# Windowed attention: the key mask written into the score banks by ScalarE instead of by a mask product

## The diff under test

From the third score step on (all blocks but the first) TensorE no longer multiplies the mask into the banks. ScalarE, at step `pt n`, after its exponentials of score step n, copies a mask of 128x512 into each of the two banks; the score products of step n+1 wait for that and accumulate onto it. GpSimd builds that mask, `mask_rows`, with its other attention constants.

```diff
+        mask_rows = sb("mask_rows", [P, 2, P], BF16)
@@ GpSimd, attention_constants
+                link(pool.memset(mask_rows[:], 0.0))
+                for j in range(2):
+                    link(pool.affine_select(out=mask_rows[cols(j, WIN)], in_=mask_rows[cols(j, WIN)], compare_op=ALU.is_ge, fill=MASKED, base=WIN,
+                                            pattern=[[0, 2], [-1, P]], channel_multiplier=1))
+                    link(pool.affine_select(out=mask_rows[cols(j, WIN)], in_=mask_rows[cols(j, WIN)], compare_op=ALU.is_ge, fill=MASKED, base=-1,
+                                            pattern=[[0, 2], [1, P]], channel_multiplier=-1))
@@ ScalarE, behind the step "sc"
+                if kind == "pt" and DUOS <= arg[0] + 1 < NDUOS:
+
+                    n = arg[0]
+                    mask = mask_rows[:].rearrange("p w s -> p (w s)").unsqueeze(1).broadcast_to([P, 2, 2 * P])
+                    for i in range(2):
+                        act.wait_ge(*is_taken(f"sc{n}_{i}"))
+                        act.activation(bank(f"sc{n + 1}_{i}")[:].rearrange("p (a c) -> p a c", a=2), mask, ACT.Copy).then_inc(*makes("mask_set"))
@@ TensorE, step "sc"
-                    mask = key_mask_first if b == 0 else key_mask
                     for i in range(2):
                         wait_free(pe, f"sc{n}_{i}")
-                        mm(bank(f"sc{n}_{i}")[:], fold[:], mask[:].rearrange("p w s -> p (w s)").unsqueeze(1).broadcast_to([P, 2, 2 * P]))
+                        if b == 0:
+                            mask = key_mask_first[:].rearrange("p w s -> p (w s)").unsqueeze(1).broadcast_to([P, 2, 2 * P])
+                            mm(bank(f"sc{n}_{i}")[:], fold[:], mask)
+                        else:
+                            pe.wait_ge(*made("mask_set", 2 * (n - DUOS) + i + 1))
                     for u in range(QUAD):
```

## The computation

```python
xn = _layernorm(x)
x = x + _L1_attn_ref(xn, Wq, Wk, Wv, Wo) + _L1_ffn_ref(xn, ...)

# _L1_attn_ref: H, WIN = 16, 64, D_H = 8
offsets = jnp.arange(W) - (W - 1)
idx = jnp.arange(Lx)[:, None] + offsets[None, :]
invalid = idx < 0
k_win, v_win = jnp.take(k, clip(idx), axis=2), jnp.take(v, clip(idx), axis=2)
scores = jnp.einsum('bhld,bhlwd->bhlw', q, k_win) * D_H ** -0.5
attn = softmax(jnp.where(invalid, -jnp.inf, scores))
ctx = jnp.einsum('bhlw,bhlwd->bhld', attn, v_win)
return ctx @ Wo

# _L1_ffn_ref: a shared expert and 8 routed ones, top 2, hidden 512, silu
```

## Where the time went without the edit

| | |
|---|---|
| time, median of 3 runs | 318.83 us (316.75 to 343.42) |
| time of the profiled execution | 315.87 us |
| its span, slowest core | 314.1 us (cores 307.7 to 314.1) |
| TensorE (PE) busy | 280.4 us (89%) |
| VectorE (DVE) busy | 178.2 us (57%) |
| ScalarE (ACT) busy | 135.8 us (43%) |
| GpSimd (POOL) busy | 122.3 us (39%) |

### Its profile

How to read it: one execution, slowest core, us unless ns; L and a number is a source line. 1 busy time by engine, 2 the same in 40 slices (tenths; PEclk the granted TensorE clock), 3 DMA queues, 4 the chain that set the end, 5 groups by cost and what they waited for, 6 DMA issues and landing times. The chain is left out here.

```text
span 314.1 us, 7534 instructions; the slowest of 8 cores (307.7 to 314.1 us)
## 1 busy us (share of the span) xinstructions
PE 280.4 (89%) x2848; PEld 230.0 (73%) x2848; DVE 178.2 (57%) x429; ACT 135.8 (43%) x329; POOL 122.3 (39%) x193
## 2 busy tenths in 40 slices
PE   6699889999996788789999998999889869999995
PEld 6324555568775677678889987779769769889994
DVE  4364685975839865242332385577554544656653
ACT  2345844278471114854224231746563422434331
POOL 7259668534946332247400004324212223423320
PEclk9799999999999799959999997999999779999999
DMA  7920000000000000000000007620000000000000
GB/s 172 317 84 0 4 0 3 0 1 2 2 2 0 2 2 3 4 0 2 2 2 2 2 0 283 216 108 2 1 3 0 2 0 0 19 2 2 1 2 17
DMA packets 3074, 9.95 MB, mean 32 GB/s; under 512 B 224, under 2 KB 1760, under 8 KB 2784
## 3 DMA queue, kind: packets, MB, share of 16 engines
q1 hardware_dynamic: 3040, 9.48, 9.3%
HBM read 9.22 MB, written 0.26 MB: 30 GB/s over the span
## 5 line engine op out<-in xcount | busy, mean ns | idle before, releaser
L1546 PE MATMUL bank<-x_parts,F_parts 128*128 128x256 f32 (+1 forms) x270 | 53.4, 331 | 6.5 <-DVE hid L1496 5.8
L1546 PE MATMUL bank<-experts,hid 128*128 128x128 f32 (+1 forms) x416 | 53.0, 292 | 1.6 <-DVE hid L1388 0.8
L1546 PEld LDWEIGHTS bank<-experts,hid 128*128 128x128 f32 (+1 forms) x416 | 49.5, 203 | 3.9 <-issue 2.6
L1546 PEld LDWEIGHTS bank<-x_parts,F_parts 128*128 128x128 f32 x270 | 37.6, 192 | 13.2 <-issue 10.4
L892 POOL CAST F_parts<-mix_chain 128x512 fp32r<-128x512 f32 x12 | 7.3, 609 | 79.5 <-issue 40.8
L1124 ACT ACTIVATE act<-bank 128x512 f32<-128x512 f32 x36 | 22.0, 610 | 34.5 <-PE bank L1546 34.1
L1546 PE MATMUL bank<-ra,bk 64*128 64x128 f32 (+1 forms) x292 | 22.2, 288 | 8.5 <-ACT A_layer L946 3.5
L1496 DVE SCALAR_TENSOR_TENSOR hid<-act,bank 128x512 f32<-128x512 f32 x36 | 24.4, 681 | 4.0 <-ACT act L1124 3.6
L1546 PEld LDWEIGHTS bank<-ra,bk 64*128 64x128 f32 x292 | 19.2, 194 | 10.2 <-issue 8.1
L1117 ACT ACTIVATE bk<-bank,neg_max 128x128 f32<-128x128 f32 x64 | 17.5, 387 | 15.1 <-DVE neg_max L1478 15.1
L932 ACT ACTIVATE xd_inv<-bank 128x512 f32<-128x512 f32 (+1 forms) x12 | 7.2, 598 | 31.8 <-PE bank L1546 31.7
(11 more groups left out here) (236 smaller groups left out, 569.8 us busy)
## 6 DMA issues: line engine op xcount, KB each, us to landing
experts<-in_W SPq DMA_DIRECT2D x3, 768.0 KB, 14.0
experts<-in_F SPq DMA_DIRECT2D x1, 2304.0 KB, 9.7
mix_chain<-in_F SPq DMA_DIRECT2D x1, 1024.0 KB, 7.0
pack_proj<-in_pack_proj SPq DMA_DIRECT2D x1, 804.0 KB, 9.9
xd_inv<-in_F SPq DMA_DIRECT2D x1, 768.0 KB, 6.6
x_tile<-in_x SPq DMA_DIRECT2D x2, 256.0 KB, 3.8
mix_chain<-in_F SPq DMA_DIRECT2D x1, 512.0 KB, 4.8
pack_mix<-in_pack_mix SPq DMA_DIRECT2D x1, 485.0 KB, 7.5
```

Of the source, the lines that this page charges most:

```text
L1546: return pe.matmul(dst, lhsT, rhs, start=start, stop=stop, skip_group_check=onto)
```

## Measured

New time over old: 0.9877, so faster.

The changed kernel took 313.94 us (median of 4 runs, 313.17 to 314.37), the kernel before, beside it, 318.28 us. The ratio is 0.9877 (95% interval 0.983 to 0.9924): faster by 3.9 us, or by 2.4 to 5.4 us. One of the four executions of the kernel before, 343.42 us, fell into a slower state of the chip, and the ratios here leave such executions out. The profiled execution took 314.12 us; its slowest core, core 0, has a span of 312.4 us.

A forecast was written before the change was run, and what follows sets the result against it. TensorE was taken to bound the kernel in the second layer; 3.5 us of removed mask products less 0.9 us lost in waits gave 2.6 us gained, 318.8 to 316.2 us, range 311.8 to 320.0 us.

The forecast's parts named there:

- TensorE bounds this stretch: Second layer, 205 to 292 us: TensorE bounds the kernel, busy 78.6 of 87 us; ScalarE is busy 39.5 us.
- the writes hide: Twelve ScalarE mask writes, 0.60 us each, about 7.2 us in all, stand before TensorE wants the bank, so the wait is hidden.
- GpSimd's added constants: GpSimd's added mask building falls around 150 us, behind its present constants and far ahead of any reader, and costs nothing.
- The price of a product: Six pairs of mask products at 0.59 us a pair on TensorE: 3.5 us leave its queue.
- What is lost in a wait behind it: TensorE arrives earlier at its waits for VectorE's hidden product, 5.8 us in all; 0.5 to 1 us lost, 0.9 in the sum.
- The guessed cause: A ScalarE mask write ahead of a tanh may lengthen TensorE's wait for the hidden product; counted within 0.5 to 1 us.
- The clock: New TensorE gaps bring one or two more low-clock stretches, time about 326 us; slower by over 2% had chance 0.05.

## Review

### Why the prediction was right, and which of its terms were not

**The main cause.** Twelve mask products have left TensorE's order of work, and ScalarE's twelve writes, which took their place, run while TensorE does other work. What is compared is the second layer's attention stretch of a core (first negated maximum to the last instruction), on cores with the same number of low-clock periods, short periods in which the clock granted to TensorE is half. With one period the stretch falls from 108.5 to between 106.0 and 106.3 us, with two from 110.1 to between 107.8 and 108.0 us.

Free of such periods the gain reads 2.2 us. Core 0 of the kernel before has none, and core 1 in a repeat of the changed kernel has its only one behind the start of the seventh score step. The negated maxima of the first and the seventh score step, before:

```profile
201.43 1.29 DVE L1478 TENSOR_REDUCE neg_max<-bank 128x4 f32<-128x512 f32 x2 [3.89 <-PE bank L1546]
...
274.36 1.29 DVE L1478 TENSOR_REDUCE neg_max<-bank 128x4 f32<-128x512 f32 x2 [2.50 <-PE bank L1546]
```

The same after the change, with the window between them at a granted clock of 1.00:

```profile
203.53 1.29 DVE L1493 TENSOR_REDUCE neg_max<-bank 128x4 f32<-128x512 f32 x2 [3.41 <-PE bank L1561]
...
274.28 1.29 DVE L1493 TENSOR_REDUCE neg_max<-bank 128x4 f32<-128x512 f32 x2 [2.07 <-PE bank L1561]
...
203.50:274.50 71.00, 63.22 (x666) 58.73 (x667) 43.12 (x113) 38.24 (x99) 22.57 (x24) 1.00 0.05 20
```

That is 72.93 us before and 70.75 after: 2.18 us for the five pairs of products that lie between, 0.44 us a pair. The sixth pair brings nothing, as is shown below.

With the mask left out altogether, neither product nor write, the stretch was as after the change, 106.0 to 106.3 us with one period. With the writes made and the products kept it was that of the kernel before, 106.9 us without a period, and the ratio of the times 0.9997 (0.9962 to 1.0033). In this stretch the products are the whole gain, and the writes cost nothing that shows.

**That TensorE bounds this stretch and the writes hide: right.** The forecast was 2.6 us gained, with the writes in time. The end of the stretch moves with TensorE's products, by 2.2 us when six pairs go and by about 2.4 us when six are added, and not with the 6 us more of ScalarE. The writes take 0.594 us each (forecast 0.60) and stand ready, on core 0, 1.1 us before the score products in the tightest of the six steps and 5.2 us in the loosest; no wait of TensorE for them appears. GpSimd's added constants cost nothing that shows either: they were in the kernel with writes and products both, whose ratio is 0.9997.

**The price of a product: too high.** The prediction took a pair of mask products at its 0.59 us of busy time, 3.5 us for six pairs. The timeline of core 0 shows what a pair really occupies. Before the change, the second products of an expert, the mask pair and the scores:

```profile
237.64 1.95 PE L1546 MATMUL bank<-experts,hid 128*128 128x128 f32 x16
...
239.43 0.59 PE L1546 MATMUL bank<-key_mask,fold 128*128 128x512 bf16 x2
239.95 1.16 PE L1546 MATMUL bank<-dx_k,A_layer 32*128 32x128 f32 x16
```

After it, the same step:

```profile
243.10 1.95 PE L1561 MATMUL bank<-experts,hid 128*128 128x128 f32 x16
...
244.97 1.16 PE L1561 MATMUL bank<-dx_k,A_layer 32*128 32x128 f32 x16
```

From the start of the expert's products to the start of the scores it is 2.31 us before and 1.87 after: 0.44 us for a pair. The 0.59 us overlap the rows beside them: the pair starts 0.16 us before the expert's products end, and ends 0.07 us behind the start of the scores. Six pairs are 2.6 us, not 3.5. With each of the twelve products issued twice the stretch grew by about 2.4 us, 0.40 us a pair, which confirms that the price is smaller. The Trainium skill, "TensorE: Matmul & The Clock Gate", Part 1, gives 215.7 ns from start to start for 512 columns at full clock, by which a pair is, as an estimate, 0.43 us; the trace agrees with 0.44.

**What is lost in a wait behind it: right in kind, 0.4 us instead of 0.9.** The prediction took 0.9 us off, because TensorE, where it comes earlier, waits longer for VectorE's hidden product (the experts' hidden values behind their tanh). The loss is in one place, the last score step. Core 0 before the change, scores, next hidden products:

```profile
281.60 1.16 PE L1546 MATMUL bank<-dx_k,A_layer 32*128 32x128 f32 x16
...
282.73 0.95 PE L1546 MATMUL bank<-x_parts,F_parts 128*128 128x256 f32 x6
```

And after it, with VectorE's hidden product between them:

```profile
285.29 1.16 PE L1561 MATMUL bank<-dx_k,A_layer 32*128 32x128 f32 x16
...
286.04 0.68 DVE L1511 SCALAR_TENSOR_TENSOR hid<-act,bank 128x512 f32<-128x512 f32 x1
...
286.86 0.95 PE L1561 MATMUL bank<-x_parts,F_parts 128*128 128x256 f32 x6 [0.41 <-DVE hid L1511]
```

The hidden products follow the scores by 1.57 us instead of 1.13: this pair's 0.44 us is given back whole, because TensorE now comes before VectorE is done. The guessed cause, a mask write that delays a tanh, has no part: without any write the waits for the hidden product were the same 6.2 us. So 2.6 - 0.4 = 2.2 us, and 2.2 was measured free of low-clock periods. Two terms that were both too large, 3.5 and 0.9, gave a difference of 2.6 that was nearly right; that much of it is luck. The forecast time of 316.2 us was 2.3 us too high although the stretch gained less than forecast: its base, 318.8 us from three executions, lay 2.2 us above the 316.6 us that 31 later ones gave.

**The clock: a risk named, and a part of the first ratio.** The prediction feared one or two more low-clock periods and set 326 us for them, 7 us above the kernel before; a period measured 1.5 to 1.6 us, so the price was too high. Their number on a core in this stretch goes from none to three with the products in place (23 periods on 16 cores, in the kernel before and in the one with writes and products both; two that follow each other without a break count as two) and from one to two without them (31 on 24 cores, in the change twice and in the kernel without a mask). At 1.6 us each the means, 1.44 and 1.29, differ by 0.2 us, and a few cores more or less would turn that. So the change adds no periods that can be shown, and the mean stretch falls by 2.4 us, from 109.1 to 106.7.

**What stays open.** 2.2 of 316.6 us is a ratio of 0.993. It lies just outside the first interval (0.983 to 0.9924) and at the edge of that of the second measurement of the same change, 0.9893 (0.9856 to 0.9931). The first 3.9 us came from few runs of the kernel before, median 318.28 us of 4; beside the experiments its medians were 316.56 of 31 runs and 316.77 of 11. But the time seems to gain more than the products explain. The median span of a core, over all cores of all executions (42 beside the experiments and 10 of the changed kernel), fell by 2.9 us, from 312.5 to 309.6 us, and the median of the mean granted clock rose from 0.967 to 0.972. With the mask left out the two are 309.8 us and 0.972, with writes and products both 312.1 us and 0.967. So some 0.7 us more may come from a little more time at full clock; whether the removed products bring that, or chance, was not settled.

### What to carry to other kernels

Price a product that is to be removed by how far the start of the next one moves, or by issuing it twice, and not by its busy time: here 0.40 to 0.44 us for a pair that shows 0.59. Look for an engine with slack whose write falls behind a bank's last reader and ahead of other TensorE work: here ScalarE took over 6 us of work, its writes stood at least 1.1 us early on core 0, and nothing ended later. Compare cores with the same number of low-clock periods before a gain of about one per cent is explained, since one such period (1.5 to 1.6 us) weighs two thirds of this change.

The Trainium skill, "PSUM — Partial Sum Buffer", The four PSUM rules, says that a ScalarE write neither sets nor clears the marks (bits) by which a bank remembers what TensorE has written, and that a product which does not start a group accumulates onto such data only where the bits are set; no run here shows the bits. In this kernel TensorE has filled both score banks whole in the first two score steps; another kernel that copies the pattern has to see to that itself.

### What the runs showed that was not expected

A wait of TensorE of 1.3 us can be followed by a period at half the clock. On core 0 after the change, behind one such wait, and the window behind it (the granted clock is the third number from the end):

```profile
226.16 1.62 PE L1561 MATMUL bank<-x_parts,F_parts 128*128 128x256 f32 x6 [1.34 <-DVE hid L1511]
227.58 2.80 PE L1561 MATMUL bank<-experts,hid 128*128 128x128 f32 x16
...
226.50:229.00 2.50, 2.50 (x13) 2.50 (x13) 0.50 (x1) 1.18 (x3) 1.01 (x2) 0.50 0.00 0
```

The sixteen products take 2.80 us instead of 1.95 at a granted clock of 0.50, the lower of the two levels, 1.2 GHz; the next window, from 230 to 234 us, is back at 1.00. The Trainium skill, "TensorE: Matmul & The Clock Gate", Part 1, names these two states, 1.2 and 2.4 GHz; the trace agrees, with windows of 0.50 and 1.00. The wait alone does not decide it: in the kernel before, core 0 had the same wait of 1.35 us and kept a clock of 1.00 behind it. With the wait filled by products that nobody reads, no core lost the clock there, but each lost it 21 to 28 us later instead.
